# Attention with experts on eight cores: the softmax normalisation moved from the probabilities to the heads' products

### What is the reference?

```python
def attn(x, w_q, w_k, w_v, w_u, b_u):            # 16 heads of 64, 1024 tokens, EMB 128, causal
    dot = jnp.einsum('bqhd,bkhd->bhqk', q / 8 ** 0.5, k / 8 ** 0.5)
    att = jax.nn.softmax(jnp.where(causal, dot, -jnp.inf), axis=-1)
    out = jnp.einsum('bhqk,bkhd->bqhd', att, v).reshape(bs, n, h * hd)
    return out @ w_u + b_u

def ffn(x, gamma, beta, Wr, br, W1, b1, W2, b2): # 8 experts, hidden 512, top 2
    probs = jax.nn.softmax(xn @ Wr + br, axis=-1)
    scores, idx = jax.lax.top_k(probs, K)
    full = relu(xn @ W1_e + b1_e) @ W2_e + b2_e  # for every expert e
    c = jnp.einsum('ef,efh->eh', jax.nn.relu(b1), W2) + b2
    output = jnp.sum(scores[..., None] * (full[idx] - c[idx] + c.sum(axis=0)), axis=2)
    return x + output

xn = layernorm(x)
x = x + attn(xn, ...) + ffn(xn, ...)
```

### What does the change do?

- GpSimd no longer divides the probabilities by their row sums; the transposes take the exponents as they are. VectorE takes the reciprocals of a head's four columns of sums in one instruction. ScalarE issues a DMA that stores them to a row in memory and, two units later, one that loads the row back to all partitions (`r_bc`). VectorE multiplies the head's product by `r_bc` into `o_n` (`head_norm`).
- The split of `o_n` into `o_1` and `o_2`, before on ScalarE and VectorE from PSUM, is on GpSimd (`split_head`), but for the last pair.
- The bias sums (`add_bias_part`) move from VectorE to GpSimd: four scalings in place and one sum.
- The q and k of a pair are projected in the last three steps of the pass two before it, where the last of the three was projected in the first step of the pass just before it. GpSimd splits all three at the end of its pass. The queue of the sync engine has the loads and spreads of a pass in another order.
- `wu_2` is made of two instructions on half the partitions each in place of a masked subtraction. `project_out` of a pair moves from step 3 to step 5 of the next pass, and `res` shares the memory of a buffer of probabilities.

```diff
@@ -46,6 +46,8 @@
...
 
+    recip_dram = nc.dram_tensor("recip_rows", (HEADS, QB, P), F32).ap()
+    recip_rows = recip_dram.rearrange("h t p -> h (t p)")
     gate_dram = nc.dram_tensor("gate_rows", ((NX + 1) * QB, P), F32).ap()
@@ -85,11 +85,14 @@
...
         prb = [sb(f"prb{i}", [P, 2 * P * (i + 1)]) for i in range(QB)]
-        nmax, rsum, rinv = sb("nmax", [P, 8]), sb("rsum", [P, 8]), sb("rinv", [P, 8])
+        res = prb[QB - 1][:, 0:NQ].rearrange("p (t e) -> p t e", e=P)
+        nmax, rsum, rinv = sb("nmax", [P, 8]), sb("rsum", [P, 4, QB]), sb("rinv", [P, 4, QB])
+        r_bc = sb("r_bc", [P, NQ])
 
...
         pT_lo = [sb(f"pT_lo{i}", [P, PT], F32R) for i in range(2)]
+        o_n = sb("o_n", [P, NQ])
         o_1 = sb("o_1", [P, 2, NQ], F32R)
@@ -188,14 +191,16 @@
...
             more_v = v < 4 * GROUPS
-            return [[("qk", 3 * (it + 1) + 2)] + hidden[0:1],
+            more_qk = [("qk", 3 * (it + 2) + k) for k in range(3)] if it + 2 < PAIRS else [None] * 3
+            jobs = [([] if it else [("qk", 5)]) + hidden[0:1],
                     [("pv", 2 * it - 1)] if it else [],
                     hidden[1:2] + ([("v", v)] if more_v else []),
-                    hidden[2:3] + ([("out", it - 1)] if it else []),
+                    hidden[2:3],
                     hidden[3:4],
-                    [("pv", 2 * it)] + ([] if it else [("gates", 0)]),
-                    ([("v", v + 1)] if more_v else []) + ([("qk", 3 * (it + 2))] if it + 2 < PAIRS else []) + [("y_first", it)],
-                    [("y_second", it)] + ([("qk", 3 * (it + 2) + 1)] if it + 2 < PAIRS else [])][u]
+                    ([("out", it - 1)] if it else []) + [("pv", 2 * it)] + ([] if it else [("gates", 0)]) + more_qk[0:1],
+                    ([("v", v + 1)] if more_v else []) + more_qk[1:2] + [("y_first", it)],
+                    [("y_second", it)] + more_qk[2:3]][u]
+            return [job for job in jobs if job]
 
@@ -354,21 +363,22 @@
...
             for it in range(PAIRS):
+                nxt = it + 1 < PAIRS
+                if it:
+                    load_w2(it)
+                if nxt:
+                    spread(it + 1, 0)
                 if it + 2 < PAIRS:
                     load_wqk(it + 2)
-                if it + 1 < NX:
+                if it:
+                    load_wu(it)
+                    load_gates(it + 1)
+                    dup_o(2 * it - 1)
+                if nxt:
                     load_w1(it + 1)
-                if it:
-                    load_w2(it)
-                    load_wu(it)
                 if it % 2 and it // 2 + 2 < GROUPS:
                     load_wv(it // 2 + 2)
-                if it:
-                    load_gates(it + 1)
-                    dup_o(2 * it - 1)
-                if it + 1 < PAIRS:
-                    spread(it + 1, 0)
-                if it + 1 < PAIRS:
+                if nxt:
                     spread(it + 1, 1)
@@ -376,8 +386,9 @@
...
                     load_gates(1)
-                if it + 1 < PAIRS:
+                if nxt:
                     dup_o(2 * it)
+            sp.wait_ge(t_ready, chunk_no(UNITS - QB + 1))
             sp.dma_start(res[:, :, :], x_t[:, 0::2, :]).then_inc(ld_res, 16)
@@ -426,15 +434,14 @@
...
                 nc.gpsimd.tensor_scalar(wu_1[:, :, :], wu_raw[:, :, :], 1.0, 1.0, ALU.mult, ALU.mult).then_inc(wu_hi_done, 1)
-                pool.wait_ge(wu_hi_done, 2 * pair + 1)
-                if pair == PAIRS - 1:
-                    nc.gpsimd.tensor_tensor(wu_2[:, :, :], wu_raw[:, :, :], wu_1[:, :, :].bitcast(F32), ALU.subtract
+                pool.wait_ge(wu_hi_done, pair + 1)
+                rows = slice(0 if pair == PAIRS - 1 else HD, P)
+                if pair < PAIRS - 1:
+                    nc.gpsimd.tensor_scalar(wu_2[0:HD, :, :], wu_raw[0:HD, :, :], 1.0, 1.0, ALU.mult, ALU.mult
                                             ).then_inc(wu_lo_done, 1)
-                    return
-                nc.gpsimd.tensor_scalar(wu_sub[:, :, :], wu_1[:, :, :].bitcast(F32), lower_half[:, :], 1.0, ALU.mult, ALU.mult
-                                        ).then_inc(wu_hi_done, 1)
-                pool.wait_ge(wu_hi_done, 2 * pair + 2)
-                nc.gpsimd.tensor_tensor(wu_2[:, :, :], wu_raw[:, :, :], wu_sub[:, :, :], ALU.subtract).then_inc(wu_lo_done, 1)
+                nc.gpsimd.tensor_tensor(wu_2[rows, :, :], wu_raw[rows, :, :], wu_1[rows, :, :].bitcast(F32), ALU.subtract
+                                        ).then_inc(wu_lo_done, 1)
+                pool.wait_ge(wu_lo_done, wu_split(pair))
 
@@ -453,6 +460,18 @@
...
                                         ).then_inc(w2_lo_done, 1)
+
+            def add_bias_part(e):
+
+                pool.wait_ge(w2_lo_done, e + 1)
+                for f in range(FB):
+                    c = w2_raw[:, P * f:P * (f + 1)]
+                    nc.gpsimd.tensor_scalar(c, c, rb1[:, FB * e + f:FB * e + f + 1], 1.0, ALU.mult, ALU.mult).then_inc(c_scaled, 1)
+                pool.wait_ge(c_scaled, FB * (e + 1))
+                if e:
+                    pool.wait_ge(c_added, e)
+                v = csum[:, :, :].rearrange("p f h -> p (f h)")
+                nc.gpsimd.tensor_tensor(v, v, w2_raw[:, :], ALU.add).then_inc(c_added, 1)
 
@@ -469,11 +488,14 @@
...
 
-            def normalise(unit):
-                pool.wait_ge(rec_done, unit + 1)
-                v = prb[slot_of(unit)][:, :]
-                nc.gpsimd.tensor_scalar(v, v, rinv[:, unit % 8:unit % 8 + 1], 1.0, ALU.mult, ALU.mult).then_inc(norm_done, 1)
-
+            def split_head(head):
+                pool.wait_ge(o_norm, head + 1)
+                if head >= 2:
+                    pool.wait_ge(out_ready, head // 2)
+                nc.gpsimd.tensor_scalar(o_1[:, head % 2, :], o_n[:, :], 1.0, 1.0, ALU.mult, ALU.mult).then_inc(o_hi, 1)
+                pool.wait_ge(o_hi, head + 1)
+                nc.gpsimd.tensor_tensor(o_2[0:HD, head % 2, :], o_n[0:HD, :], o_1[0:HD, head % 2, :].bitcast(F32), ALU.subtract
+                                        ).then_inc(o_lo, 1)
 
@@ -504,31 +526,27 @@
...
             split_w1(0)
-            for unit in range(AHEAD - 1):
-                normalise(unit)
             split_wv(1)
...
                 nxt = it + 1 < PAIRS
-                for u in range(STEPS):
-                    unit = STEPS * it + u
-                    if unit + AHEAD - 1 < UNITS:
-                        normalise(unit + AHEAD - 1)
-                    if u == 0 and nxt:
-                        split_qk(3 * (it + 1) + 1)
-                    if u == (1 if it else 0) and nxt:
-                        split_qk(3 * (it + 1) + 2)
-                    if u == (3 if nxt else 1):
-                        split_w2(it)
-                    if u == 4 and it + 2 < PAIRS:
-                        split_wqk(it + 2)
-                    if u == (5 if nxt else 4):
-                        split_wu(it)
-                    if u == 6 and nxt:
-                        split_w1(it + 1)
-                    if u == 7 and it % 2 and it // 2 + 2 < GROUPS:
-                        split_wv(it // 2 + 2)
-                    if u == 7 and it + 2 < PAIRS:
-                        split_qk(3 * (it + 2))
+                if it == 0:
+                    split_qk(4)
+                    split_qk(5)
+                split_w2(it)
+                if it:
+                    split_head(2 * it - 1)
+                if it + 2 < PAIRS:
+                    split_wqk(it + 2)
+                add_bias_part(it)
+                split_wu(it)
+                if nxt:
+                    split_w1(it + 1)
+                    split_head(2 * it)
+                if it % 2 and it // 2 + 2 < GROUPS:
+                    split_wv(it // 2 + 2)
+                if it + 2 < PAIRS:
+                    for k in range(3):
+                        split_qk(3 * (it + 2) + k)
 
@@ -577,8 +595,10 @@
...
                 act.wait_ge(max_done, unit + 1)
-                v, m = prb[slot_of(unit)][:, :], slice(unit % 8, unit % 8 + 1)
-                nc.scalar.activation(v, v, ACT.Exp, bias=nmax[:, m], scale=-1.0, accum_out=rsum[:, m]).then_inc(exp_done, 1)
+                head, slot = unit // QB, slot_of(unit)
+                v, m = prb[slot][:, :], slice(unit % 8, unit % 8 + 1)
+                nc.scalar.activation(v, v, ACT.Exp, bias=nmax[:, m], scale=-1.0, accum_out=rsum[:, head % 4, slot:slot + 1]
+                                     ).then_inc(exp_done, 1)
 
@@ -588,15 +608,26 @@
...
 
-            def head_hi(head):
-                act.wait_ge(o_ready, head + 1)
-                if head >= 2:
+            def last_pair_hi(head, half):
+                act.wait_ge(o_norm, head + 1 + int(head == HEADS - 1 and half is HALVES[1]))
+                if head == HEADS - 2:
                     act.wait_ge(out_ready, head // 2)
-                nc.scalar.activation(o_1[:, head % 2, :], ps[:, head_bank(head), :], ACT.Copy).then_inc(o_hi, 1)
```

(128 more changed lines are left out.)

### Where does the old version spend its time?

How to read it: one execution, slowest core, us unless ns; L and a number is a source line. 1 busy time by engine, 2 the same in 40 slices (tenths; PEclk the granted TensorE clock), 3 DMA queues, 4 the chain that set the end, 5 groups by cost and what they waited for, 6 DMA issues and landing times.

```text
span 253.8 us, 4089 instructions; the slowest of 8 cores (247.6 to 253.8 us)
## 1 busy us (share of the span) xinstructions
PE 221.1 (87%) x1239; PEld 186.8 (74%) x1239; DVE 209.5 (83%) x487; ACT 174.2 (69%) x359; POOL 167.8 (66%) x216
## 2 busy tenths in 40 slices
PE   6399959989979994999969996999799995999995
PEld 6278848967768783877858794978588784778894
DVE  2967899999869985599888987899848985799983
ACT  2347969858956896368957797659926796549931
POOL 3719774877866996467867897759864793537320
PEclk9959986999999999899999999999979998999999
DMA  5528237473772339134581629331851439220201
GB/s 128 101 85 179 73 64 155 90 213 64 144 170 70 116 69 219 30 92 111 117 196 45 142 49 216 90 124 40 163 131 32 138 65 219 50 78 26 62 4 41
DMA packets 16086, 26.66 MB, mean 105 GB/s; under 512 B 2204, under 2 KB 6976, under 8 KB 16064
## 3 DMA queue, kind: packets, MB, share of 16 engines
q1 hardware_dynamic: 16064, 26.40, 45.1%
HBM read 10.12 MB, written 0.28 MB: 41 GB/s over the span
## 4 chain that ended last, share of the span: by engine, by line
POOL 27%; PE 26%; DVE 17%; DMA 12%; issue 9%; ACT 5%; SPq 3%; DVEq 0%; POOLq 0%
PE ps L987 8%; POOL prb L475 8%; DMA k_c<-k_hi 8%; PE ps L957 5%; POOL k_lo L470 4%; DVE prb L724 4%; DVE csum L762 4%; PE ps L967 4%; SPq L327 3%; POOL q_lo L470 3%; DVE pT_lo L736 3%; POOL k_hi L468 3%; DMA xs<-x 2%; PE ps L911 2%; ACT prb L581 2%
## 5 line engine op out<-in xcount | busy, mean ns | idle before, releaser
L475 POOL TENSOR_SCALAR prb<-prb,rinv 128x1024 f32<-128x1024 f32 (+1 forms) x64 | 52.4, 819 | 58.7 <-DVE rinv L730 58.7
L581 ACT ACTIVATE prb<-prb,nmax 128x1024 f32<-128x1024 f32 (+1 forms) x64 | 53.0, 829 | 22.3 <-DVE nmax L724 22.2
L724 DVE CUSTOM_DVE_ANT_0 prb<-ps,mask 128x1024 f32<-128x1024 f32 (+1 forms) x64 | 52.1, 815 | 15.1 <-PE ps L957 15.0
L589 ACT ACTIVATE pT_hi<-ps 128x256 fp32r<-128x256 f32 (+1 forms) x96 | 46.6, 519 | 20.2 <-PE ps L967 20.0
L736 DVE TENSOR_TENSOR pT_lo<-ps,pT_hi 128x256 fp32r<-128x256 f32 (+1 forms) x96 | 54.0, 591 | 6.5 <-ACT pT_hi L589 6.3
L967 PE MATMUL ps<-ident,prb 128*128 128x128 f32 x320 | 47.7, 281 | 5.3 <-DVE pT_lo L736 3.7
L967 PEld LDWEIGHTS ps<-ident,prb 128*128 128x128 f32 x320 | 38.1, 145 | 15.2 <-issue 8.0
L957 PE MATMUL ps<-k_hi,q_zd 128*128 128x256 f32 (+1 forms) x96 | 31.1, 379 | 15.6 <-DMA k_c<-k_hi 15.0
L987 PE MATMUL ps<-pT_hi,vv 128*128 128x256 f32 (+2 forms) x120 | 40.0, 349 | 0.0
L987 PE MATMUL ps<-pT_lo,vv 128*128 128x256 f32 (+2 forms) x120 | 37.9, 337 | 0.0
L957 PEld LDWEIGHTS ps<-k_hi,q_zd 128*128 128x128 f32 x96 | 17.4, 192 | 20.9 <-DMA k_c<-k_hi 17.6
(11 more groups left out here) (144 smaller groups left out, 479.2 us busy)
## 6 DMA issues: line engine op xcount, KB each, us to landing
w_raw<-w SPq DMA_DIRECT2D x16, 256.0 KB, 3.0
q_zd<-q_hi SPq DMA_DIRECT2D x15, 256.0 KB, 3.3
k_c<-k_lo SPq DMA_DIRECT2D x15, 256.0 KB, 4.0
k_c<-k_hi SPq DMA_DIRECT2D x15, 256.0 KB, 4.6
g_bc<-gate_rows SPq DMA_DIRECT2D x9, 256.0 KB, 3.9
q_zd<-q_lo SPq DMA_DIRECT2D x16, 128.0 KB, 3.3
o<-o SPq DMA_DIRECT2D x14, 128.0 KB, 2.3
wqk_raw<-w_qk SPq DMA_DIRECT2D x8, 128.0 KB, 2.3
```

Of the source, the lines that this page charges most:

```text
L475: nc.gpsimd.tensor_scalar(v, v, rinv[:, unit % 8:unit % 8 + 1], 1.0, ALU.mult, ALU.mult).then_inc(norm_done, 1)
L581: nc.scalar.activation(v, v, ACT.Exp, bias=nmax[:, m], scale=-1.0, accum_out=rsum[:, m]).then_inc(exp_done, 1)
L589: nc.scalar.activation(pT_view(pT_hi[head % 2], unit, c), chunk_view(unit, c), ACT.Copy).then_inc(t_hi, 1)
L724: nc.vector.tensor_tensor_reduce(prb[slot_of(unit)][:, :], score_view(unit), mask[:, NK - n:NK], 1.0, MASKED, ALU.add, ALU.min, nmax[:, m] ...
```

### How fast was the old version?

| | us |
|---|---|
| time, median of 2 runs | 254.06 (253.68 to 254.43) |
| time of the profiled execution | 255.58 |
| its span, slowest core (1) | 253.8 |
| spans of the 8 cores | 247.6 to 253.8 |
| TensorE busy | 221.1 (87%) |
| VectorE busy | 209.5 (83%) |
| ScalarE busy | 174.2 (69%) |
| GpSimd busy | 167.8 (66%) |

### Faster or slower?

Slower: a run takes 75.9% more time than it did.

| | us |
|---|---|
| kernel after, median of 11 runs | 448.65 (442.37 to 459.67) |
| kernel before, median of 10 runs | 254.51 (252.25 to 258.46) |
| ratio | 1.759, 95% interval 1.750 to 1.768 |
| profiled execution: span of the slowest core (7) | 449.4 |
| spans of the 8 cores | 438.2 to 449.4 |

A forecast was written before the change was run, and what follows sets the result against it. TensorE was taken as nearly full mid-span, held up by 15.0 us of waits for the next pair's q and k. 254 less about 14 of waits, less 2 for start and hand-over, plus 4 for new waits: 242 us, range 235 to 252.

The forecast's parts named there:

- plus 4 for new waits: Added to the sum: ScalarE waiting for the reciprocal's store, VectorE for its row, a longer last head, late splits; 4 us.
- the way to the slower side: Tiny-element stores issue or land slowly behind the spreads; some 1.5 us for each of 16 heads, 262 us; slower had chance 0.10.
- who pays: In the slow case, ScalarE stands at each load and VectorE at each head product, some 1.5 us per head.
- TensorE's wait for `k_c`: Scores wait for the next pair's spread, six waits, 15.0 us; projecting and splitting a pair earlier removes nearly all.
- about 25: VectorE sheds bias sums, reciprocals and heads' low parts, gains head products and fewer reciprocals: some 25 us less work.
- a gain of 12: Whole kernel: 254 us less about 14 of waits, less 2 for start and hand-over, plus 4 for new waits.
- 242 us: The forecast time of the whole kernel, range 235 to 252, with chance 0.74 of faster.
- 32 DMA issues on ScalarE: ScalarE's added DMA issues, at the sync engine's 0.62 us each, were estimated at 20 us.

### Why was the prediction wrong: the landing of the small store was put at almost nothing?

**The main cause.** The change stores each head's 512 reciprocals as 512 single writes of 4 bytes that lie side by side in 2 KB of memory. On the chain of the kernel after, such a store landed 9.5 to 31.6 us after its issue, and while these stores were under way the other transfers of the core landed late too. The kernel went from 254.51 to 448.65 us. With the same 512 writes placed 64 bytes apart (and the load reading a fixed row) the store landed in 3.3 us and the kernel took 256.49 us, beside 257.74 us for the kernel before on that chip; with the round trip left out it took 246.76 us.

**The step that failed: "plus 4 for new waits".** The prediction added 4 us for all new waits, ScalarE's for the store among them. It named slow landings of the small store as the way to the slower side, but priced them at 1.5 us for each of 16 heads and put 262 us as the worst. Neither price came from a row. The store on the chain took 18.9, 9.5, 31.6, 14.0 and 19.4 us for five heads running, and over the whole kernel it is 43% of the chain, some 195 us. The term was too small by some fifty times: the kernel after took 202 us more than the same kernel without the round trip (448.65 against 246.76, on two chips). No row of the trace before held a store of single elements, the nearest were transfers of 256 KB that landed in 3.0 to 4.6 us.

**The second step that failed: who pays.** The prediction let ScalarE stand at the load and VectorE at the head product, and left the rest of the DMA traffic as it was. With the dense store kept and nothing waiting for it the kernel still took 374.89 us: GpSimd waited 75.6 us for `w_raw` and 53.0 for `wqk_raw`, TensorE 27.5 for `k_c`, and on the chain stood the copy of `o_1` (18%) and the load into `r_bc` (13%). So over half of the loss, some 118 of 194 us, came without any wait for the store, through the transfers that it held up, and moving that wait to another engine would not have saved the change.

**What it was not.** Not the number of small packets: at 64 bytes apart the page counts the same 10908 packets under 512 bytes. Not the round trip and its place in ScalarE's order: with the four reciprocals of a partition stored as one run of 16 bytes, and VectorE reading the row with a stride, the store landed in 3.2 us and the kernel took 255.96. Not far partitions meeting in the same bytes: at 8 bytes apart it took 300.8 us ordered by partition and 293.74 ordered by tile. What the loss goes by, in these runs, is how closely the single writes lie:

| writes in 64 bytes | store to landing, us | kernel, us | before on that chip, us |
|---|---|---|---|
| 1, of 4 bytes | 3.3 | 256.49 | 257.74 |
| 4, of 16 bytes | 3.2 | 255.96 | 257.74 |
| 8, of 4 bytes | 5.4 and 7.4 (by tile, by partition) | 293.74 and 300.8 | 255.74 |
| 16, of 4 bytes | 9.5 to 31.6 (on the chain) | 448.65 | 254.51 |

The landings of the first three rows are medians over the 16 stores. 64 bytes is the widest spacing that was tried, and not a size that the runs single out.

**Where the time goes after the packets.** The shortest store was issued at 170.79 us, its packets had passed the DMA engines by about 172.2, and it landed 8 us later with those engines mostly idle: the time is between the last byte sent and the semaphore. The Trainium skill, DMA: Bandwidth & Descriptors, section "Anatomy of one DMA — SWDGE (gpsimd) path", which describes a DMA of GpSimd, says that a semaphore update waits for the receipt of the data write, which can cause "a surprisingly long delay especially when the write target is HBM"; the trace of this store, which ScalarE issued, agrees, with 8 us. The same page of the Trainium skill, section "Queues, rings and completion order", says that on one DMA engine the increment lands only after every earlier write of that engine, across its queues. That would carry the delay from ScalarE's queue to the sync engine's, and the loads of `w_raw` that landed after 15.6 us in place of 3.0 agree. The longest store shows more than that: it was issued at 183.95 us, and its packets passed only between 199.5 and 211.5, so transfers were also held back before they moved. Why is not shown. The Trainium skill's same page, section "Specifications", says that transfers under 512 bytes are done by read-modify-write. The runs say that this alone isn't the price: 4-byte writes 64 bytes apart landed in 3.3 us.

**What the prediction had right, and what not.** Two of its steps are borne out once the store is out of the way. TensorE's wait for `k_c`, 15.0 us before, was gone when q and k were projected and split a pair earlier. And VectorE got 21 us of work less (209.5 to 188.1 us) where about 25 had been worked out. Without the round trip the kernel gained 11 us, 257.74 to 246.76. The sum had a gain of 12 with 4 us of new waits set against it, so up to 16 without them, and this run has none for the store or the row. The gain was not the 15 us of the wait, since up to 10 us came back as a new one: `project_out` waits for the copy of `o_1`, which the sync engine issues behind four spreads and three loads. And even with a store that lands in 3.2 us the whole kernel took 255.96 us, 9 us more than without the round trip. So 4 us for new waits would have been too little there as well, and 242 us was not in reach.

One smaller term erred the other way: 32 DMA issues on ScalarE were put at 20 us, at 0.62 us each, and took some 11, at 0.38 us for a store and 0.33 for a load. The price was in the landing.

**What stays open.** Where in the memory the dense writes queue was not isolated. The spacing also sets how much memory a store covers, 2, 4 or 32 KB; the packed store covers 2 KB and loses nothing, so the extent alone is not it, but writes of 4 bytes at one spacing over another extent were not run. Neither was it isolated how much the eight cores, which all store alike, add to each other: the loads held up beyond the landing of a core's own store hint at it, but a core's trace does not show another's writes. A dense store into on-chip memory was not tried.

### What carries over to other kernels?

Turning a column held across partitions into a row by storing single elements side by side in memory cost 9.5 to 31.6 us of landing time here, with eight cores doing it, and delayed other transfers of the core; store a contiguous run per partition and undo the order with a strided read on the engine that uses the row. Price a new kind of transfer by its landing, not by its issue or its bytes, and when no row of the trace has its like, widen the range. When the DMA engines are idle in the slices and yet DMA leads the chain, look for writes that have been sent and not acknowledged.

### What did the runs show of the hardware?

- 512 writes of 4 bytes, 2 KB in all, landed in 3.3 us at 64 bytes apart, in 5.4 to 7.4 at 8 bytes and, on the chain, in 9.5 to 31.6 side by side. In the shortest of these the packets had passed the DMA engines within 1.4 us of the issue.
- Such a store slows the core's other transfers with nothing waiting for it: 374.89 us against 256.49.
- Issuing it is cheap and warns of nothing: 0.38 us on ScalarE's queue, against 0.33 for the packed one.
- TensorE's mean granted clock was 0.77 in the kernel after, where TensorE stood idle 43% of the span, and 0.95 in the kernel before. Its busy time was 256.1 us in place of 221.1 for the same 1239 matmuls: waits cost a second time.
- VectorE took 1.08 us in place of 0.69 for a 128x512 product when one operand was read with a stride of 16 bytes.
